# A hybrid network on one core: the first stages as one stage by batches, and the turn of hidden rows ahead of gate and up

## What was changed

The five first stages become one, `opening`. x is loaded in four parts, one for each batch. Statistics, scaling, turn, projection to q and k and projection to v go batch by batch; the banks are two for the turn, three for q and k, two for v and one for Hadamard. ScalarE alone adds the bias of q and k, VectorE that of v. The butterfly levels of W2 stand on VectorE between the batches, and the four Hadamard products behind the last projection. The zeroing store is issued behind the loads. The unused tile of ones goes.

In the expert tiles TensorE turns the hidden rows of tile q-2 ahead of gate and up of tile q-1, not behind them, and makes the result of q-2 behind them as before. ScalarE copies the turned hidden rows ahead of the silu.

```diff
--- before.py
+++ after.py
@@ -879,10 +879,11 @@
                 if q < SL:
                     chosen[q] = pe.value_load(EXP[0:1, q:q + 1], min_val=0, max_val=E - 1)
                     turn_rows(q)
+                if q >= 2:
+                    turn_hidden(q - 2)
                 if 1 <= q <= SL:
                     gate_up(q - 1, chosen[q - 1])
                 if q >= 2:
-                    turn_hidden(q - 2)
                     result(q - 2, chosen[q - 2])
             pe.wait_ge(hr, SL)
             pe.wait_ge(xtc, SL)
@@ -910,16 +911,17 @@
             for b in range(FIRST):
                 silu(b)
             for q in range(SL + 2):
+                if q >= 2:
+                    act.wait_ge(ht, q - 1)
+                    if q >= 4:
+                        act.wait_ge(yd, q - 3)
+                    nc.scalar.copy(HRT[q % 2][:, :, :], htp[q % 2][:, 0:F].rearrange("p (k n) -> p k n", k=KT)).then_inc(htc, 1)
                 if 1 <= q <= SL:
                     act.wait_ge(gu, q)
                     if q >= 3:
                         act.wait_ge(hr, q - 2)
                     nc.scalar.activation(SG[(q - 1) % 2][:, :], gup[(q - 1) % 2][:, 0:F], ACT.Silu).then_inc(sg, 1)
                 if q >= 2:
-                    act.wait_ge(ht, q - 1)
-                    if q >= 4:
-                        act.wait_ge(yd, q - 3)
-                    nc.scalar.copy(HRT[q % 2][:, :, :], htp[q % 2][:, 0:F].rearrange("p (k n) -> p k n", k=KT)).then_inc(htc, 1)
                     act.wait_ge(yd, q - 1)
                     if q >= 5:
                         act.wait_ge(yst[(q - 2) % 3], 16 * ((q - 2) // 3))
@@ -1270,73 +1272,141 @@
     pass
 
 
-def load_constants(nc, C, consts):
-
-    with Stage(nc, "constants") as s:
-        ld, made = s.sem("loaded"), s.sem("made")
+def opening(nc, name, X, XN, XT, QKT, W, w2h, C, consts):
+
+
+    H8 = W["W2T"].shape[0] // P
+    with Stage(nc, name) as s:
+        wqk, wv = s.sb("w_qk", [P, KT, 2 * DM]), s.sb("w_v", [P, KT, DM])
+        bqk, bv = s.sb("bias_qk", [P, 4]), s.sb("bias_v", [P, DM])
+        a = [s.sb(f"w2_{i}", [P, H8, DM]) for i in range(2)]
+        had = s.sb("had", [P, P])
+        xp = [s.ps(f"xp{i}") for i in range(2)]
+        qb = [s.ps(f"qk_bank{i}") for i in range(3)]
+        vb = [s.ps(f"v_bank{i}") for i in range(2)]
+        hb = s.ps("had_bank")
+        N = Norm(nc, s, X, XN, XT, C, xp)
+        xl = [s.sem(f"x_loaded{b}") for b in range(BATCH)]
+        (il, wl, hl, cl, made, qm, qc, vm, vc, steps, hm, hc, st) = (s.sem(n) for n in (
+            "ident_loaded", "weights_loaded", "w2_loaded", "places_loaded", "cleared", "qk_made", "qk_copied", "v_made",
+            "v_copied", "hadamard_step", "hadamard_made", "hadamard_copied", "w2_stored"))
         blk = s.block()
 
         @blk.sync
         def _(sp):
-            sp.dma_start(C.ident[:, :], consts["ident"]).then_inc(ld, 16)
-            sp.dma_start(C.places[:, :], consts["places"]).then_inc(ld, 16)
-            sp.dma_start(C.X[:, :, :], consts["x"].rearrange("b (t p) d -> p (b t) d", p=P)).then_inc(ld, 16)
-            sp.wait_ge(made, 2)
+            x = consts["x"].rearrange("b (t p) d -> p (b t) d", p=P)
+            for b in range(BATCH):
+                sp.dma_start(X[:, b * TB:(b + 1) * TB, :], x[:, b * TB:(b + 1) * TB, :]).then_inc(xl[b], 16)
+                if b == 0:
+                    sp.dma_start(C.ident[:, :], consts["ident"]).then_inc(il, 16)
+                    sp.dma_start(wqk[:, :, :], tiles(W["a_qk"])).then_inc(wl, 16)
+                    sp.dma_start(bqk[:, :], W["a_qk_bias"]).then_inc(wl, 16)
+                    sp.dma_start(wv[:, :, :], tiles(W["a_v"])).then_inc(wl, 16)
+                    sp.dma_start(bv[:, :], W["a_v_bias"].broadcast_to([P, DM])).then_inc(wl, 16)
+            sp.dma_start(a[0][:, :, :], tiles(W["W2T"])).then_inc(hl, 16)
+            sp.dma_start(had[:, :], consts["hadamard"]).then_inc(hl, 16)
+            sp.dma_start(C.places[:, :], consts["places"]).then_inc(cl, 16)
+            sp.wait_ge(made, 1)
             rows = C.moe_xs.rearrange("(q p) d -> p q d", p=P)
             sp.dma_start(rows, C.zero[:, :].unsqueeze(1).broadcast_to([P, NT + 7, DM])).then_inc(C.zeroed, 16)
-            sp.wait_ge(ld, 48)
+            sp.wait_ge(hc, 4)
+            sp.dma_start(tiles(w2h), a[0][:, :, :]).then_inc(st, 16)
+            sp.wait_ge(cl, 16)
+            sp.wait_ge(st, 16)
 
         @blk.gpsimd
         def _(pool):
-            nc.gpsimd.memset(C.ones[:, :], 1.0).then_inc(made, 1)
             nc.gpsimd.memset(C.zero[:, :], 0.0).then_inc(made, 1)
-            pool.wait_ge(made, 2)
-
-
-def hadamard_weights(nc, name, w2, had, w2h):
-
-
-
-    H8 = w2.shape[0] // P
-    with Stage(nc, name) as s:
-        a = [s.sb(f"a{i}", [P, H8, DM]) for i in range(2)]
-        h = s.sb("had", [P, P])
-        bank = [s.ps(f"bank{i}") for i in range(4)]
-        ld, steps, made, copied, st = (s.sem(n) for n in ("loaded", "dve_step", "made", "copied", "stored"))
-        blk = s.block()
-
-        @blk.sync
-        def _(sp):
-            sp.dma_start(a[0][:, :, :], tiles(w2)).then_inc(ld, 16)
-            sp.dma_start(h[:, :], had).then_inc(ld, 16)
-            sp.wait_ge(copied, 4)
-            sp.dma_start(tiles(w2h), a[0][:, :, :]).then_inc(st, 16)
-            sp.wait_ge(st, 16)
+            N.roots(pool)
+
+        @blk.tensor
+        def _(pe):
+            def project_qk(b, j):
+                n = 4 * b + j
+                if n >= 3:
+                    pe.wait_ge(qc, n - 2)
+                for k in range(KT):
+                    mm = nc.tensor.matmul(qb[n % 3][:, :], wqk[:, k, j * P:(j + 1) * P], XT[:, k, b * SEQ:(b + 1) * SEQ],
+                                          start=(k == 0), stop=(k == KT - 1))
+                mm.then_inc(qm, 1)
+
+            def project_v(t):
+                if t >= 2:
+                    pe.wait_ge(vc, t - 1)
+                for k in range(KT):
+                    mm = nc.tensor.matmul(vb[t % 2][:, 0:DM], XT[:, k, t * P:(t + 1) * P], wv[:, k, :],
+                                          start=(k == 0), stop=(k == KT - 1))
+                mm.then_inc(vm, 1)
+            pe.wait_ge(il, 16)
+            N.turn(pe, 0)
+            pe.wait_ge(wl, 64)
+            for b in range(BATCH):
+                pe.wait_ge(N.copied, 2 * (b + 1))
+                project_qk(b, 0)
+                project_qk(b, 1)
+                if b + 1 < BATCH:
+                    N.turn(pe, b + 1)
+                project_qk(b, 2)
+                project_qk(b, 3)
+                for t in range(TB * b, TB * b + TB):
+                    project_v(t)
+            pe.wait_ge(hl, 32)
+            pe.wait_ge(steps, 24)
+            for i in range(4):
+                if i >= 1:
+                    pe.wait_ge(hc, i)
+                nc.tensor.matmul(hb[:, :], had[:, :], a[1][:, 2 * i:2 * i + 2, :].rearrange("p a n -> p (a n)"),
+                                 start=True, stop=True).then_inc(hm, 1)
+
+        @blk.scalar
+        def _(act):
+            def copy_qk(b, j):
+                n = 4 * b + j
+                act.wait_ge(qm, n + 1)
+                nc.scalar.activation(QKT[:, j, b * SEQ:(b + 1) * SEQ], qb[n % 3][:, :], ACT.Identity, bias=bqk[:, j:j + 1]
+                                     ).then_inc(qc, 1)
+            N.copy(act, 0)
+            act.wait_ge(wl, 64)
+            for b in range(BATCH):
+                copy_qk(b, 0)
+                copy_qk(b, 1)
+                if b + 1 < BATCH:
+                    N.copy(act, b + 1)
+                copy_qk(b, 2)
+                copy_qk(b, 3)
 
         @blk.vector
         def _(dve):
-            dve.wait_ge(ld, 32)
-            n = 0
-            for lvl in range(3):
+            def butterfly(lvl):
                 x, y, g = a[lvl % 2], a[(lvl + 1) % 2], 1 << lvl
+                dve.wait_ge(hl, 32)
+                if lvl > 0:
+                    dve.wait_ge(steps, 8 * lvl)
                 for i in range(H8):
                     if i & g:
                         continue
                     for dst, op in ((i, ALU.add), (i + g, ALU.subtract)):
                         nc.vector.tensor_tensor(y[:, dst, :], x[:, i, :], x[:, i + g, :], op).then_inc(steps, 1)
-                        n += 1
-                dve.wait_ge(steps, n)
+
+            def values(b):
+                for t in range(TB * b, TB * b + TB):
+                    dve.wait_ge(vm, t + 1)
+                    nc.vector.tensor_tensor(XN[:, t, :], vb[t % 2][:, 0:DM], bv[:, :], ALU.add).then_inc(vc, 1)
+            for b in range(BATCH):
+                dve.wait_ge(xl[b], 16)
+                N.statistics(dve, b)
+                N.scale(dve, b)
+                if b == 0:
+                    dve.wait_ge(wl, 64)
+                if b >= 2:
+                    butterfly(b - 2)
+                if b >= 1:
+                    values(b - 1)
+            butterfly(2)
+            values(BATCH - 1)
```

(19 more changed lines are left out.)

## The computation

```python
# block 1: attention with 8 heads on the layer-normalised x
n = layernorm(x)                        # each row: (x - mean) / sqrt(var + 1e-5)
q, k, v = n @ w_qkv + b_qkv             # 256 -> 3 x 256
x += softmax(q @ k.T) / sqrt(256) @ v @ w_proj + b_proj      # per head
# blocks 2 and 4: feed forward, hidden width 1024
h = fwht(silu(n @ W1.T) * (n @ W3.T))   # fast Hadamard transform over 1024
x += h @ W2.T                           # the kernel transforms W2 once instead of h
# block 3: causal attention with 32 heads; block 5: gated delta net; block 7: gated scan
# blocks 6 and 8: mixture of 8 experts
e, score = argmax(n @ router), sigmoid(max(n @ router))      # one expert for each row
r = n * score
x += (silu(r @ gate[e]) * (r @ up[e])) @ down[e]             # 256 -> 256 -> 256
x += (silu(n @ sgate) * (n @ sup)) @ sdown                   # shared expert
```

## The kernel as it stood

| | |
|---|---|
| time, median of 3 (lowest to highest) | 4650.03 us (4638.96 to 4663.01) |
| profiled execution: time / span | 4662.02 us / 4660.2 us |
| mean granted clock of TensorE | 0.921 of full speed |
| busy share PE / VectorE / ScalarE / GpSimd | 88% / 58% / 49% / 14% |
| DMA from 0 to 20 us | 93% busy, 307 GB/s |
| first butterfly on VectorE starts | 21.41 us |
| four Hadamard products on TensorE start / take | 29.85 us / 5.09 us |
| store of the transformed W2 is issued | 35.70 us |
| first statistics of the layer norm | 41.02 us |
| q and k projection starts | 60.79 us |
| v projection starts | 96.71 us |
| first score of the first attention | 114.06 us |
| granted clock from 120 to 144 us / from 152 to 160 us | 0.50 / 1.00 |
| expert tiles, 23 in each of two blocks, start | 4217 us and about 4530 us |

### One profiled run, no edit

One profiled execution on the slowest core, in us unless ns is written; L12 is line 12 of the kernel. 1 busy time (PEld: TensorE's weight loads), 2 busy tenths in 40 slices (PEclk: granted clock), 3 DMA queues, 4 the chain that ended last, 5 costly groups with the idle time before them and its releaser, 6 DMA issues. The chain is left out here.

```text
span 4660.2 us, 79489 instructions
## 1 busy us (share of the span) xinstructions
PE 4116.7 (88%) x27906; PEld 2752.5 (59%) x27906; DVE 2687.4 (58%) x7033; ACT 2263.5 (49%) x6179; POOL 650.4 (14%) x567
## 2 busy tenths in 40 slices
PE   5987988888888699968999999999999999978777
PEld 3555545555455466645667667666666666754444
DVE  3564357777733688865665665565666666432532
ACT  1551146666511466645565555655655656532121
POOL 0000010000000144431111111111111111111311
PEclk8788988898898799988999999999999999989879
DMA  2000000000000555553332332332322333222102
GB/s 71 1 1 24 22 30 2 2 2 2 4 21 8 167 204 206 208 171 70 85 81 72 85 84 70 85 79 68 83 75 74 76 84 79 63 67 69 34 28 80
DMA packets 402161, 318.91 MB, mean 68 GB/s; under 512 B 289201, under 2 KB 339057, under 8 KB 399729
## 3 DMA queue, kind: packets, MB, share of 16 engines
q1 hardware_dynamic: 398704, 305.53, 22.8%
q0 software_dynamic: 3072, 8.39, 0.6%
HBM read 195.94 MB, written 117.88 MB: 67 GB/s over the span
## 5 line engine op out<-in xcount | busy, mean ns | idle before, releaser
L2234 ACT ACTIVATE d_heads_VP<-d_heads_chain,d_GALL 128x128 f32<-128x128 f32 x512 | 187.5, 366 | 664.3 <-PE d_heads_chain L2136 662.7
L2380 DVE SCALAR_TENSOR_TENSOR d_heads_S<-d_heads_S,d_GALL,d_heads_chain 128x128 f32<-128x128 f32 x768 | 232.4, 344 | 436.6 <-PE d_heads_chain L2141 436.6
L599 ACT ACTIVATE b_heads_PR<-b_heads_sc,b_heads_NM 128x384 f32<-128x384 f32 (+3 forms) x512 | 272.5, 534 | 206.7 <-DVE b_heads_NM L667 206.7
L1844 DVE SCALAR_TENSOR_TENSOR d_front_CY<-d_front_proj,d_CW,d_front_CY 128x511 f32<-128x511 f32 (+2 forms) x384 | 274.1, 745 | 72.2 <-ACT d_front_CY L1762 67.7
L2050 PE MATMUL d_heads_value<-all_XT,d_heads_WVZ 128*128 128x512 f32 x512 | 272.7, 616 | 29.8 <-DMA d_heads_WVZ<-w_d_qkvz 29.8
L2313 POOL TENSOR_TENSOR d_heads_RM<-d_heads_MS,d_heads_mhalf 128x4 f32<-128x4 f32 x128 | 130.3, 1018 | 1202.4 <-DVE d_heads_MS L2393 1202.4
L2358 DVE SCALAR_TENSOR_TENSOR d_heads_CY<-d_heads_value,d_CW,d_heads_CY 128x511 f32<-128x511 f32 (+2 forms) x384 | 284.9, 742 | 1.8
L2071 PE MATMUL d_heads_value<-d_heads_WVZ,all_XT 128*128 128x256 f32 x1024 | 273.8, 391 | 11.0 <-DVE d_heads_CY L2358 11.0
L2168 PE MATMUL d_heads_projected<-d_heads_WO,d_heads_OT 128*128 128x256 f32 x1024 | 275.5, 393 | 0.7 <-ACT d_heads_OT L2253 0.7
L2141 PE MATMUL d_heads_chain<-d_heads_VP,d_heads_KD 64*128 64x128 f32 x1792 | 220.8, 323 | 54.1 <-ACT d_heads_VP L2234 54.1
L2372 DVE SCALAR_TENSOR_TENSOR d_heads_UU<-d_heads_chain,d_GALL,d_heads_VB 128x128 f32<-128x128 f32 x448 | 156.6, 350 | 193.3 <-PE d_heads_chain L2123 193.3
(11 more groups left out here) (330 smaller groups left out, 8946.1 us busy)
## 6 DMA issues: line engine op xcount, KB each, us to landing
d_kq<-d_front_KQ SPq DMA_DIRECT2D x64, 768.0 KB, 4.4
d_heads_KQ<-d_kq SPq DMA_DIRECT2D x64, 768.0 KB, 4.9
d_heads_GE<-d_gerows SPq DMA_DIRECT2D x128, 256.0 KB, 5.3
d_front_GR<-d_grows SPq DMA_DIRECT2D x32, 512.0 KB, 6.5
d_it<-d_front_LI SPq DMA_DIRECT2D x64, 256.0 KB, 2.1
d_l<-d_front_LI SPq DMA_DIRECT2D x64, 256.0 KB, 4.0
d_heads_ITB<-d_it SPq DMA_DIRECT2D x128, 128.0 KB, 2.7
d_heads_INV<-d_l SPq DMA_DIRECT2D x256, 32.0 KB
```

What stands on the lines that cost most here:

```text
L599: nc.scalar.activation(PR[p % 3][j][:, 0:width(p)], SC[p % 2][j][:, 0:width(p)], ACT.Exp, bias=NM[:, u % 2, t, slot:slot + 1], scale=-1.0 ...
L1844: stt(y, FB[2 * (i % 2) + c][:, 0:SEQ - j], CW[:, n, 3 - j:4 - j], y, ALU.mult, ALU.add).then_inc(convstep if j < 3 else convs, 1)
L2380: stt(S[:, h, :], S[:, h, :], gate(i, GEL0 + h, c), R[h][:, HD:2 * HD], ALU.mult, ALU.add).then_inc(su, 1)
```

## Timing with the edit

Change in run time: -1.5%.

| | before | after |
|---|---|---|
| time, median (lowest to highest) | 4656.52 us (4638.96 to 5277.81) | 4578.15 us (4577.07 to 4583.86) |
| ratio after / before, 95% interval | | 0.9847 (0.9813 to 0.9880) |
| profiled execution: time / span | 4662.02 / 4660.2 us | 4577.07 / 4575.3 us |
| first score of the first attention | 114.06 us | 74.12 us |
| from there to the router of the first expert block | 4051.7 us | 4037.1 us |

The median of before counts one slow execution of 5277.81 us, which the ratio leaves out. The ratio is 71 us of 4650 us, with 56 to 87 us as its interval; the two traces differ by 85 us. They split into 39.9 us in front of attention, 14.6 us in the middle, where no code differs, and 30.4 us in the part with the two expert blocks.

The account below looks back on a forecast made before the run. The prediction took TensorE's own order of work to set the end in both places. The opening's 33 us and the expert tiles' 27 us made 60 us together, giving 4590 us, with 4566 to 4614 us as the range.

Parts of the forecast that it names:

- The waits in front of the projections go: Opening: loads and butterflies run beside TensorE's work, so waits such as 4.9 and 5.2 us for projection weights go.
- The opening gives 33 us: Opening stage: 11, 54, 3, 7 and 6 us put attention's start near 81 us, not 114.06 us, 33 us earlier.
- Each tile loses a wait of 0.60 us, 46 of them 27 us: Expert tiles: gate and up cover ScalarE's copy of turned hidden rows, saving TensorE 0.60 us per tile, 27 us in all.
- The rival: Attention: closer packed opening leaves clock at 0.60, 220 busy us become 282, 62 us return, about 4652 us; called unlikely.

## Review

### Why the prediction came out nearly right, and where its sum was off

Predicted were 4590 us, 60 us below the kernel before, with 4566 to 4614 us as the range. The median was 4578.15 us, ratio 0.9847 or 71 us (56 to 87): inside the range, with more gained than forecast.

The main cause of the gain is the opening. TensorE stood still for 54.5 of its first 114.1 us, and in the kernel after for 21.6 of 74.1 us; the one stage runs the loads, the butterflies and the layer norm of the later batches beside the projections, and attention starts 40 us earlier (74.1 us for 114.1 us, and 73.7 us in the kernel with the new opening alone, whose time fell by the ratio 0.9883). The second is the order in the expert tiles, which took 28 us out of their loops (170.1 to 141.7 us); alone it gave the ratio 0.9925.

- **The waits in front of the projections go.** Right. No wait for weights is left. With the Hadamard work put back as a stage of its own behind the opening, attention started 16 us later, with one new wait of 15.3 us. With the one stage but whole turns and whole projections in place of batches it started 9 us later.
- **The opening gives 33 us.** The term that was off: 40 us. Start of the first turn 9.5 us for 11 forecast; turns and projections 48.1 us for 54; waits inside them 3.5 us for 3; Hadamard 7.5 us (61.1 to 68.6) for 7; store and barrier 5.5 us for 6: 74.1 us for 81. The largest miss is the work itself, sized by the 54.5 us it took before "at about the same clock". Some 4.4 us of it is shorter products: q and k took 30.4 us for 30.7, v 14.5 for 16.2, the turns 5.2 for 7.6. Eight turns in a row took 1.97 us at a time before, and 1.04 to 1.10 us after the first eight in the kernel after, so the products left half rate and stayed out of it to the end of the opening. The other 2.0 us are products that now start before the end of the group in front of them.
- **Each tile loses a wait of 0.60 us, 46 of them 27 us.** The mechanism is right: ScalarE copies the turned hidden rows under gate and up, and the product is ready in time. The loops lost 28 us, but the sum is right by luck, because three errors cancel. The regular tile shrank by 0.83 us (3.94 to 3.11): a wait of TensorE in the trace begins when the last product ends, but without it the next product starts before that end, 0.23 us behind the turn where it had been 0.99. Against that, the first period of each block grew from 1.94 to 3.11 us, and some loads of rows come late: a load has 2.15 us from its issue to its turn where it had 2.98, and takes 2.2 us in the median and up to 3.7. With six row buffers in place of three the late ones disappeared and the loops took 137.0 us; with three they took 140.1 to 146.5 us in four traces. "TensorE: Matmul & The Clock Gate" of the Trainium skill says that an isolated matmul cannot hide its drain (Step-by-step: what each phase is for), and gives a single bf16 matmul a constant of 398 cycles at 2.4 GHz on top of its columns, 0.17 us (Single matmul latency). Here the traces show 0.76 - 0.60 = 0.16 us beyond the wait, on float32 products. The size agrees, but it is no measurement of the drain, as the profile models where a product ends; the 0.76 us go from start to start and do not depend on that.
- **The rival, that a closer packed opening leaves attention at a lower clock and takes 62 us back.** It did not happen: the first attention took 244.7 us, for 252.6. Nor did the opening speed it up: 251.4 us with the new opening alone, 245.2 us with the old opening and the new tiles. Its length goes with the mean clock granted in it, 0.78 in the two long ones and 0.81 in the two short ones, most of it in how long the clock stays at half near its start: at 0.50 from 120 to 144 us before, from 75 to 100 us with the new opening alone, from 74 to 90 us after. What sets that stretch is open.
- **What no term foresaw.** The middle, with the same code in all kernels, took 4051.7 us in the trace of before and 4034.6 to 4040.8 us in the six others with a changed opening or changed tiles. It lies in TensorE's busy time (3672.4 us before, 3657.1 us after, for the same 26507 products), which fits a lower clock: in the first attention, which has 8 us of it, the mean granted clock was 0.78 and 0.81. The clock column of the whole middle, 0.93 in both, is too coarse to show it. Part of it is that the profiled execution of before took 4662 us where its medians were 4650 to 4659 us. By the ratios, what the opening and the tile loops do not account for is 14 us with the new opening alone (54 less 40.3), 11 us with the new tiles alone (35 less 23.6), 3 us in the kernel after (71 less 68.3) and nothing with six row buffers (72 less 72.3), each give or take 7 us or more. Whether any of it is a gain is open: with the kernel before delayed by 9 us the trace showed a middle of 4044.7 us, but the time rose by the full 9 us.

### What to carry to other kernels

Sum up from the trace for how long the busiest engine stands still in front of its first long stage. Here small stages, each with loads and a barrier of its own, left it idle for half of that time. Putting them into one stage gave 31 of the 40 us with whole turns and whole projections kept, and the order by batches the other 9. To size a wait that an order of instructions removes, compare start to start of the two instructions with the same pair elsewhere without a wait; the wait column begins at the modelled end of the last product (0.60 us shown, 0.76 us gained). And when a loop gets faster, ask which transfer has the least slack, and count from the code how many tiles ahead it is issued: here a load was issued one tile ahead, about 0.96 us into the period, and had 2.98 us to its turn in a period of 3.94 us and 2.15 us in one of 3.11 us. It took 2.2 us in the median, and 5 of the 44 periods grew to 3.4 us or more. Slack is held against the slowest load, not the median: in the kernel before delayed by 9 us, whose loads also had 2.98 us, loads of up to 3.7 us stretched six periods.

### What the runs showed of the hardware

At the start of an execution the windows can show a granted clock of 1.00 while TensorE runs at half rate. The first turns in the kernel after took twice what the second ones do, and the first four q and k products 5.42 us where they took 3.60 us later, all in windows with 1.00 (timeline and windows of the kernel after):

```profile
9.46 1.94 PE L177 MATMUL open_xp<-all_ident,all_XN 128*128 128x128 f32 x8 [9.46 <-DVE all_XN L160]
12.17 5.42 PE L1329 MATMUL open_qk_bank<-all_XT,open_w_qk 128*128 128x512 f32 x8 [0.77 <-ACT all_XT L184]
...
17.43 1.04 PE L177 MATMUL open_xp<-all_ident,all_XN 128*128 128x128 f32 x8
```

```profile
9.00:12.00 3.00, 1.94 (x8) 1.57 (x8) 1.15 (x4) 1.15 (x2) 0.00 (x0) 1.00 1.09 373
12.00:15.00 3.00, 2.83 (x4) 1.31 (x5) 1.84 (x10) 0.02 (x1) 1.01 (x1) 1.00 1.10 347
```

The Trainium skill ("TensorE: Matmul & The Clock Gate", What's actually happening) has the array throttled by default, with activity to release it. The durations agree with that, and the clock column of the first 15 us does not. In the kernel with all turns ahead of the projections, all four groups of eight turns took 1.94 to 1.97 us, up to 25.5 us, with 1.00 shown from 9 to 26 us.

A load of 128 KB that lands in 2.2 us in the median took up to 3.7 us in the kernel after, and each of the five late ones had a packet of kind instruction (0.02 MB) on queue q8 in its time. That this is the cause was not tested.
